# Zero products in TensorE's waits: from all 128 by 128 of the array to a 32 by 32 corner

### Which function is being tuned?

```python
x = L0_attn_x                                    # (4, 512, 256) float32
x = _layernorm(x + _L0_attn_ref(x, Wq, Wkv, Wo))          # 32 query heads, 8 key heads of 64, causal, rotary
x = _layernorm(x + _L0_ffn_ref(x, ...))                   # Hadamard mix, up/gate 256 -> 1024, down
x = _layernorm(x + _L1_attn_ref(x, w_attn, w_proj))       # 16 heads of 16, causal
x = _layernorm(x + _L1_ffn_ref(x, ...))                   # 8 experts, top 2, and a shared expert
```

### What does the change do?

The zero products take 32 rows of the zero tile as moving operand and 32 by 32 as weights, and write 32 rows of the bank. Their number, their places, the type (bf16) and the 512 columns streamed by each are as before.

```diff
         def keep_clock(pe, dst, n):
 
             for _ in range(n):
-                pe.matmul(dst[:], zeros16[:, 0:P], zeros16[:], start=True, stop=True)
+                pe.matmul(dst[0:ROWS1, :], zeros16[0:ROWS1, 0:ROWS1], zeros16[0:ROWS1, :], start=True, stop=True)
```

### What does the profiler show before the change?

The page is one execution under the profiler, slowest core; times in us unless marked ns, Lnnn a source line. Parts: engine busy times, 40 slices in busy tenths (PEclk is TensorE's granted clock), DMA queues, the critical chain, the costliest instruction groups (busy, mean ns, idle before and its releaser), DMA issues.

```text
span 335.1 us, 7118 instructions; the slowest of 8 cores (331.5 to 335.1 us)
## 1 busy us (share of the span) xinstructions
PE 324.1 (97%) x2262; PEld 267.7 (80%) x2265; DVE 244.4 (73%) x770; ACT 220.4 (66%) x570; POOL 193.8 (58%) x186
## 2 busy tenths in 40 slices
PE   7999999999999999999999999999999999999993
PEld 2768697897896987987978776888998777759992
DVE  2789888898888888888988538554276877545974
ACT  3468998978879779788789714744336888603320
POOL 0636078369779678788654721187757984302331
PEclk9999999999999999999999999988889999999987
DMA  7379321302211112012012114004352221000000
GB/s 191 106 208 312 112 68 33 115 5 80 65 35 34 33 35 68 1 35 65 6 33 65 35 33 157 1 2 126 101 168 63 65 72 55 4 0 2 2 0 31
DMA packets 11188, 21.98 MB, mean 66 GB/s; under 512 B 4112, under 2 KB 4752, under 8 KB 10768
## 3 DMA queue, kind: packets, MB, share of 16 engines
q1 hardware_dynamic: 11152, 21.53, 21.8%
HBM read 21.00 MB, written 0.52 MB: 64 GB/s over the span
## 4 chain that ended last, share of the span: by engine, by line
PE 84%; DVE 5%; issue 3%; ACT 2%; POOL 2%; DMA 2%; POOLq 0%; DVEq 0%; SPq 0%; ACTq 0%
PE bank L460 11%; PE bank L427 11%; PE bank L382 9%; PE bank L443 9%; PE bank L1206 6%; PE bank L469 5%; PE bank L1789 5%; PE bank L1230 4%; PE bank L1469 4%; PE bank L1482 3%; PE bank L408 3%; PE bank L136 2%; PE bank L1116 2%; PE bank L1504 2%; DMA a_o_t<-in_x_cols 2%
## 5 line engine op out<-in xcount | busy, mean ns | idle before, releaser
L629 ACT ACTIVATE a_probs<-bank,a_nmax 128x256 f32<-128x256 f32 (+3 forms) x128 | 67.0, 530 | 13.9 <-DVE a_nmax L763 12.8
L763 DVE CUSTOM_DVE_ANT_0 bank<-bank,mask_rows 128x256 f32<-128x256 f32 (+3 forms) x128 | 60.7, 506 | 5.4 <-PE bank L427 5.0
L427 PE MATMUL bank<-a_k_t,a_q_t 128*128 128x256 f32 (+2 forms) x256 | 60.5, 345 | 0.7 <-ACT a_probs L629 0.7
L930 POOL TENSOR_TENSOR a_qk<-a_q_cos,a_q_sin 128x320 f32<-128x320 f32 (+2 forms) x36 | 28.7, 797 | 43.1 <-DVE a_q_sin L738 43.1
L443 PE MATMUL bank<-ident,a_probs 128*128 128x128 f32 x320 | 47.2, 274 | 0.4 <-ACT a_probs L629 0.3
L443 PEld LDWEIGHTS bank<-ident,a_probs 128*128 128x128 f32 x320 | 37.5, 140 | 5.4 <-ACT a_probs L629 2.1
L637 ACT COPY a_probs_t<-bank 128x512 f32<-128x512 f32 x64 | 36.8, 589 | 7.2 <-PE bank L443 6.6
L427 PEld LDWEIGHTS bank<-a_k_t,a_q_t 128*128 128x128 f32 x256 | 38.3, 189 | 3.7 <-issue 3.0
L382 PE MATMUL bank<-a_w_qkv,x_t 128*128 128x384 f32 x192 | 39.3, 342 | 1.0 <-ACT x_t L667 1.0
L460 PE MATMUL bank<-a_probs_t,a_v 128*64 128x512 f32 (+3 forms) x256 | 38.0, 439 | 0.0
L382 PEld LDWEIGHTS bank<-a_w_qkv,x_t 128*128 128x128 f32 x192 | 32.5, 188 | 2.3 <-issue 1.5
(11 more groups left out here) (180 smaller groups left out, 697.6 us busy)
## 6 DMA issues: line engine op xcount, KB each, us to landing
a_spread<-a_by_row SPq DMA_DIRECT2D x32, 128.0 KB, 2.9
a_w_raw<-in_w_qkv SPq DMA_DIRECT2D x8, 384.0 KB, 3.9
w_raw<-in_w_experts SPq DMA_DIRECT2D x5, 512.0 KB, 3.5
a_ug_raw<-in_w_ug SPq DMA_DIRECT2D x8, 256.0 KB, 4.1
a_w_out<-in_w_o SPq DMA_DIRECT2D x1, 2048.0 KB, 13.5
raw_room<-in_w_experts SPq DMA_DIRECT2D x4, 512.0 KB, 4.2
down<-in_w_dp SPq DMA_DIRECT2D x1, 1024.0 KB, 6.7
raw_room<-in_w_qk SPq DMA_DIRECT2D x1, 1024.0 KB, 5.1
```

The source lines that it names most:

```text
L427: mm = pe.matmul(s_bank[c][:, col:col + wide], q_t[:, h, t * P:(t + 1) * P], k_t[m][:, 0:wide], start=(m == 0 and (t, col) == tiles[0]), s ...
L629: e = act.activation(probs[:, h % 2, PROB_AT[t]:PROB_AT[t] + w], s_bank[c][:, col:col + w], ACT.Exp, bias=nmax[:, h % 2, t:t + 1], scale=- ...
L763: m = dve.tensor_tensor_reduce(at, at, mask_rows[:, T - (t + 1) * P:], -1.0, -MASKED, ALU.add, ALU.min, nmax[:, h % 2, t:t + 1])
L930: return pool.tensor_tensor(qk[:, t, lo:hi, :].rearrange("p h d -> p (h d)"), q_cos[:, ring, at], q_sin[:, ring, at], ALU.add)
```

### What were the times without the change?

| | before |
|---|---|
| median of 3 runs | 334.52 us |
| the profiled execution, its own time | 336.91 us |
| its span (slowest core, core 4) | 335.1 us |
| PE busy | 324.1 us, 97% |
| PEld busy | 267.7 us, 80% |
| DVE, ACT, POOL busy | 244.4, 220.4, 193.8 us |
| chain that ended last | PE 84%, DVE 5%, issue 3%; the zero products' line 2% |
| core 0 | 331.5 us, granted TensorE clock 0.998 |
| core 4 | 335.1 us, granted TensorE clock 0.971 |
| cores 0 to 3 (median) | 332.3 us, clock 0.993 |
| cores 4 to 7 (median) | 334.5 us, clock 0.975 |

### What happened to the run time?

New time over old: 1.0307, so slower.

The kernel with the 32 by 32 corner took 344.78 us (median of 4 runs, 342.56 to 347.61) against 334.42 us for the kernel before (median of 4 runs by now, 334.21 to 334.7): ratio 1.0307, 95% interval 1.0257 to 1.0358, so 3.1% slower. The profiled execution took 346.63 us, with a span of 344.8 us on its slowest core.

A forecast was written before the change was run, and what follows sets the result against it. TensorE was taken to bound the kernel, filling its waits with zero products. The sum was 334.5 less 0 to 0.4 us for shorter drains, with no change likeliest at 334.5 us, range 333.4 to 341.

The forecast's parts named there:

- The failed step: At all zero products: same places and lengths, nothing lost to the clock, 334.5 less 0 to 0.4 us.
- a zero product at full clock holds up the work behind it as long as before: Ahead of the transposes, 12.57 to 13.44 us: 0.22 us each, unchanged with the 512 columns streamed.
- The strongest rival: Half clock at first projection, after first norm and after 295.5 us: 2 to 3 us each, about 341 us; slower 0.33.
- The small way to faster: Stretch at 226 us, at 0.81: fewer cells at work could gain the slowest core up to 3 us; faster 0.17.

The follow-up runs named there:

- the second run: Zero products of all 128 rows and 32 columns everywhere, against the kernel before, run once more: 354.97 us, ratio 1.0619.

### Why was the prediction wrong?

The main cause of the 3.1% is that zero products on 32 rows of the array do not raise TensorE's clock at the start and do not keep it up reliably in the later waits. The kernel runs at half clock, 1.2 in place of 2.4 GHz, for part of the first projections and again behind the last norm, and on five of the eight cores of the profiled execution a second time in the first attention. With only the columns put back (32 rows, 128 columns) it took 343.97 us, as slow as the 344.78 us of the 32 by 32 corner; with 64 rows it took 337.94 us; with no zero products at all it took 340.48 us.

- **The failed step: that a corner does the clock's work as well as the whole array, so that the loss of clock stands in the sum at nothing.** The forecast was 334.5 less 0 to 0.4 us, from the lengths alone: a product streams 512 columns as before and holds up real work for as long as before. I had taken the unchanged time of a product for an unchanged effect on the clock. The runs showed in its place that the first 20 zero products took 0.44 us each to the last on all eight cores, 8.71 us in place of 6.1 to 7.3 us, and that the 24 matmuls of the first projection behind them took 5.9 to 6.7 us in place of 4.4 to 4.5. From 24 to 28 us PE was busy for 4.00 of 4.00 us at a granted clock of 0.50 on core 5, and for 3.25 us at 1.00 in the kernel before. The Trainium skill ("TensorE: Matmul & The Clock Gate", Part 1) says that the clock is set "based on how busy the PE has been recently"; the busy share of the profile did not foretell it here, as the fuller stretch was the slower one, and the rows in use made the difference.
- **Right: a zero product at full clock holds up the work behind it as long as before.** I read 0.22 us from the four ahead of the first transposes; with the corner these took 0.24 us each, and the ten behind them 0.23 us in both kernels. What was missed is that one takes 0.45 us at half clock, so that a zero product that does not hold the clock costs twice. Without any, the kernel was 3.5 us faster than with 32 rows and all columns.
- **The strongest rival that I named, that a corner does not count as work and real products start at half clock in three places, was near to what happened, and its sum was not.** I gave 2 to 3 us to each place, the first projection, the first norm and the last norm, and about 341 us in all, with a chance of 0.33 for slower. The start cost 3.5 to 3.7 us on the three cores where only the raising failed. On the five others the clock fell a second time, in the first attention, and the start cost 7.0 to 8.2 us: on core 5 the zero products held up the projection by 1.5 us, the projection took 2.2 us longer (4.42 to 6.57 us), and the second fall, to about 31 us, cost the other 4.5. I had read one projection in place of all of the work with waits up to 30 us. The first norm cost nothing: on core 5 the difference is 8.21 us at 210.84 us and 8.21 us still at 222.59 us. The last norm cost 2.3 us and the experts behind it 1.1 us, or 2.3 against a core at full clock; with the corner in these last two groups alone the kernel took 337.46 us, 3.4 us more than before, so this place costs its own loss whatever the start did.
- **The small way to faster, that less of the array at work keeps back a stretch at 0.81 in the dense products behind the first norm, was not met.** In the profile of the corner that stretch read 1.00 and 1.8 us came back on core 5, but cores 0 and 3 read 0.81 at 324 to 328 us. In executions of the kernel before in which all cores stood at 0.994 or more, it took the same 334 us in the median, so this is no gain of the change. The one kernel with fewer columns and all rows had 160 us at 0.81 and took 355 us.

The range ended at 341 us, inside the rival's own sum: three places of 2 to 3 us are 340.5 to 343.5 us. The measured 344.78 us lies beyond even that, as the sum counted only the matmuls of one group at each place. That 341 us came as near as it did is partly luck, since one of its three places cost nothing and another, on the slowest core, cost about three times its price.

### What carries over to other kernels?

Give zero products that are there for the clock all 128 rows of the array: here 32 rows did not raise it and lost it in some waits, and 64 rows held a full clock but did not raise it, while the time of each was the same at the same clock. Look at the granted clock in stretches of a few microseconds behind each wait, on every core, and at the duration of the first matmuls, not at the busy share: the slowest core alone would have shown a fall that seven of eight did not have. A filler that does not hold the clock can be worse than none (343.97 us with 32 rows, 340.48 us with none), since real work queues behind it.

### What did the runs show of the hardware?

- Raising and holding the clock are two things. With 64 rows the 20 products from 1.2 to 9.9 us ran at 0.44 us each to the last, while the waits at 19, 22.7 and 298 us passed at 1.00. With 128 rows both worked. The table counts the cores of eight on which the clock fell to 0.50, in the profiled execution of each kernel.

| zero products | raise the clock at the start | first attention (16 to 32 us) | first norm | last norm |
|---|---|---|---|---|
| 128 rows, 128 columns | yes | 0 | 0 | 0 |
| 128 rows, 32 columns | yes | 0 | 0 | 0 |
| 64 rows, 128 columns | no | 0 | 0 | 0 |
| 32 rows, 128 columns | no | 1 | 1 | 8 |
| 32 rows, 32 columns | no | 5 | 0 | 8 |
| none | none there | 8 | 3 | 8 |

- Zero products of 128 rows and 32 columns brought on a granted clock of 0.81 from 13 us for some 160 us, in all 4 executions of the second run on all cores (352.1 to 353.6 us, mean clock 0.91), and once in 14 executions of the kernel before that ran beside the experiments, on two cores. The corner has the same 32 columns and did not have it, but its first projection ran in part at half clock; the products of 64 rows had 128 columns and did not have it either. Whether the columns or the step from few columns to a full array at full clock matters was not tried, and the cause stays open. The Trainium skill ("TensorE: Matmul & The Clock Gate", Part 1) names a peak-current limiter at 13/16 of the full clock, and 0.81 agrees with that level. It says that the limiter takes a whole die, and the measurement here differs: pairs of cores stood apart, with mean clocks of 0.997 and 0.999 on cores 6 and 7 of one execution and 0.914 and 0.911 on cores 4 and 5 beside them.
- At the start the clock column reads 1.00 while each of the 20 zero products takes 0.44 us, twice the full-clock time. The column is no evidence ahead of the first change that it records.
